# Cross-attention and a routed FFN: each tile's expert read within the product ahead, split weights kept in pieces of 4 KB, and a fourth expert loaded before the expert tiles

### What is the reference?

```python
# x (8, 256, 256), ctx (8, 1601, 256); G = 16 heads, DG = 16; fp32
def xattn(ref_feat, sup_feat, ...):
    sup = relu(sup_feat @ W_fc.T + b_fc)
    ref = relu(ref_feat @ W_fc.T + b_fc)
    q = (ref @ W_q.T + b_q).reshape(bs, N1, G, DG)
    k = (sup @ W_k.T + b_k).reshape(bs, -1, G, DG)
    p = softmax(einsum('bqhd,bkhd->bhqk', q, k) / sqrt(DG))
    out_h = einsum('bhqk,bkf->bhqf', p, sup)
    attn = einsum('bhqf,hjf->bqhj', out_h, Wv).reshape(bs, N1, 256) + b_v
    return ref + attn

def ffn(x, ...):                     # 2048 tokens, 8 experts, top 2, I = 512
    base_y = silu_mul(x @ base_gate_up) @ base_down
    probs = softmax(x @ gate_w)
    w, idx = top_k(probs, 2); w = w / w.sum(-1)
    out = sum over e of comb[:, e] * (silu_mul(x @ expert_gate_up[e]) @ expert_down[e])
    return out + base_y

x = x + xattn(layernorm(x), ctx)
x = x + ffn(layernorm(x))
```

### What was edited?

Four things are changed. TensorE reads a tile's expert and threshold not ahead of its products but behind the third matmul of the products of the tile ahead, and keeps the expert in a register for the down product; from tile 16 on the late loads are waited for as a whole. `w_at` is laid out in pieces of 128 x 1024, each one contiguous block, and an expert is loaded by two transfers whose runs are of 4 KB. A fourth expert is loaded by SyncE behind the first five row loads, where the scattered rows and the ranking's tables lay before, and ScalarE loads four late ones. The splitting of the weights begins three phases later, the filling of the empty slots six phases later, the store of 128 empty rows of `token_sums` moves from the setup to the attention, and the low half of the gate weights is computed behind the second of four steps.

```diff
--- before.py
+++ after.py
...
@@ -232,9 +232,7 @@
                   .then_inc(ones_in, 16)
 
                 sp.dma_start(t.xrest[:, :, :], tokens[:, QT:, :]).then_inc(t.x_rest_in, 16)
-                sp.wait_ge(empty_done, 2)
-                sp.dma_start(acc[N:N + P, :], t.empty[:, 0:D]).then_inc(small_in, 16)
-                sp.wait_ge(small_in, 16 * (len(t.bias_in) + 3))
+                sp.wait_ge(small_in, 16 * (len(t.bias_in) + 2))
                 sp.wait_ge(ones_in, 16)
 
             @block.gpsimd
...
@@ -678,6 +676,8 @@
                 .then_inc(piece_lo_done, 1)
 
         def pool_empty_slots(pool, p):
+            if p == 0:
+                pool.dma_start(sums[N:N + P, :], t.empty[:, 0:D]).then_inc(empty_out, 16)
             pool.dma_start(slot_x.rearrange("(t p) r -> p t r", p=P)[:, SLOT_PART * p:SLOT_PART * (p + 1), :],
                            t.empty[:, :].unsqueeze(1).broadcast_to([P, SLOT_PART, ROW])).then_inc(empty_out, 16)
 
@@ -694,10 +694,9 @@
 
         def sp_store_piece(sp, p):
             e, i = weight_piece(p)
-            cols = slice(i * PIECE, (i + 1) * PIECE)
             sp.wait_ge(piece_lo_done, p + 1)
-            sp.dma_start(w_at[e][:, 0, cols], piece_hi[:, :].bitcast(F32)).then_inc(piece_out, 16)
-            sp.dma_start(w_at[e][:, 1, cols], piece[:, :]).then_inc(piece_out, 16)
+            sp.dma_start(w_at[e, 0, i], piece_hi[:, :].bitcast(F32)).then_inc(piece_out, 16)
+            sp.dma_start(w_at[e, 1, i], piece[:, :]).then_inc(piece_out, 16)
 
         def sp_load_x(sp, b, u_resid):
             unit_out(sp, u_resid)
@@ -835,8 +834,8 @@
                             sp_load_group(sp, *behind(b, g, 2))
                         if last + 1 < PHASES:
                             sp_load_values(sp, *behind(b, g, 1))
-                        if 0 < p <= WEIGHT_PIECES:
-                            sp_store_piece(sp, p - 1)
+                        if 0 < p - WEIGHTS_FROM <= WEIGHT_PIECES:
+                            sp_store_piece(sp, p - WEIGHTS_FROM - 1)
                         if g == 2 and at + 2 < B:
                             sp_load_x(sp, b + 2, body_unit(b, at, 1, "xres", 0))
                         if active(at, g, "p"):
@@ -848,8 +847,8 @@
                         if active(at, g, "v"):
                             cb, c = behind(b, g, 5)
                             sp_store_values(sp, [body_unit(b, at, g, "v", i) for i in range(2)], cb, c)
-                        if p < WEIGHT_PIECES:
-                            sp_load_piece(sp, p)
+                        if 0 <= p - WEIGHTS_FROM < WEIGHT_PIECES:
+                            sp_load_piece(sp, p - WEIGHTS_FROM)
                         if last + 7 < PHASES:
                             sp_load_chunk(sp, p + 7, *behind(b, g, 7))
                         if g == 0 and at > 0:
...
@@ -888,10 +887,10 @@
                             pool_low_x(pool, b + 1)
                         if active(at, g, "fhi"):
                             pool_fc_low(pool, p + 6, c)
-                        if p < WEIGHT_PIECES:
-                            pool_piece(pool, p)
-                        if p < SLOT_PARTS:
-                            pool_empty_slots(pool, p)
+                        if 0 <= p - WEIGHTS_FROM < WEIGHT_PIECES:
+                            pool_piece(pool, p - WEIGHTS_FROM)
+                        if 0 <= p - EMPTY_FROM < SLOT_PARTS:
+                            pool_empty_slots(pool, p - EMPTY_FROM)
                         if g == 0:
                             pool_residual(pool, b, resid_unit(b, at))
 
...
@@ -1105,7 +1107,9 @@
 
 
 WEIGHT_PIECES = (E + 1) * PIECES
+WEIGHTS_FROM = 3
 SLOT_PART = 3
+EMPTY_FROM = 6
 SLOT_PARTS = SLOT_TILES // SLOT_PART
 
 
@@ -1155,23 +1159,26 @@
             def lend(name, shape, dt=F32):
                 return lent.enter_context(nc.sbuf_tensor(name, shape, dt))
 
-            sizes = [T * D, T * ROW, KC * N, KC * N, W2, FT * TW, FT * TW, TW, TW, N] + [T * E] * 6
-            lend("resident", [P, E * W2 - sum(sizes)])
+            lend("resident", [P, (EARLY - 1) * W2])
+            rows = lend("rows", [P, T, ROW])
+            ex, pr, rank, comb, scan0, scan1 = [lend(name, [P, T, E])
+                                                for name in ("ex", "pr", "rank", "comb", "scan0", "scan1")]
+            scan = [scan0, scan1]
+            lt = [lend(f"lt{c}", [E, TW]) for c in range(TC // 2)]
+            lend("unused", [P, W2 - T * ROW - 6 * T * E - TC // 2 * TW])
+            lt += [lend(f"lt{c}", [E, TW]) for c in range(TC // 2, TC)]
             y = lend("y", [P, T, D])
-            rows = lend("rows", [P, T, ROW])
             xh = lend("xh", [P, KC, N], F32R)
             xl = lend("xl", [P, KC, N], F32R)
             wb = lend("wb", [P, W2], F32R)
             hh = lend("hh", [P, FT, TW], F32R)
             hl = lend("hl", [P, FT, TW], F32R)
             sil = [lend(f"sil{i}", [P, TW]) for i in range(2)]
-            lt = lend("lt", [E, N])
-            ex, pr, rank, comb, scan0, scan1 = [lend(name, [P, T, E])
-                                                for name in ("ex", "pr", "rank", "comb", "scan0", "scan1")]
-            scan = [scan0, scan1]
+            used = TC // 2 * TW + T * D + 2 * KC * N + W2 + 2 * FT * TW + 2 * TW
+            if used < (E - EARLY) * W2:
+                lend("rest", [P, (E - EARLY) * W2 - used])
             ranking = lend("ranking", [P, 4, KC * P])
             hf = [lend(f"hf{i}", [P, TW]) for i in range(2)]
-        assert sum(sizes) <= (E - EARLY) * W2
         ends = ranking[0:1, 0:2, :].rearrange("p i n -> p (i n)")[:, 0:SLOT_TILES * E].rearrange("p (n e) -> p n e", e=E)
         below, ones = [ranking[:, 2 + i, 0:P] for i in range(2)]
 
@@ -1252,7 +1259,9 @@
                 eng.wait_ge(s, value)
 
         def load_expert(eng, dst, e, s):
-            eng.dma_start(dst.bitcast(F32), w_at[e].rearrange("p a n -> p (a n)")).then_inc(s, 16)
+            for a in range(2):
+                eng.dma_start(dst[:, a * WE:(a + 1) * WE].rearrange("p (i n) -> p i n", n=PIECE).bitcast(F32),
+                              w_at[e, a].rearrange("i p n -> p i n")).then_inc(s, 16)
 
 
 
@@ -1295,7 +1304,7 @@
                       .then_inc(y_in[c], 16)
                 sp.dma_start(gw[:, :, :], gate_w.rearrange("(k p) e -> p k e", p=P)).then_inc(gw_in, 16)
                 load_expert(sp, wb[:, :], E, wb_in)
-                for e in range(EARLY):
+                for e in range(EARLY - 1):
                     load_expert(sp, wall[:, e * W2:(e + 1) * W2], e, early_in)
 
                 def store_y(c):
@@ -1312,6 +1321,7 @@
                 sp.wait_ge(rows_out, 16 * TOP * T)
                 for n in range(XG):
                     load_rows(n)
+                load_expert(sp, wall[:, (EARLY - 1) * W2:EARLY * W2], EARLY - 1, early_in)
                 store_y(TC - 1)
                 for n in range(XG, SLOT_TILES):
                     load_rows(n)
@@ -1338,9 +1348,10 @@
                     q = slice(c * TQ, (c + 1) * TQ)
                     pool.wait_ge(v_done, c + 1)
                     pool.tensor_tensor(rstd[:, q], vare[:, q], half[:, q], ALU.pow).then_inc(r_done, 1)
-                pool.wait_ge(gwh_done, 1)
-                pool.tensor_tensor(gwl[:, :, :], gw[:, :, :], gwh[:, :, :].bitcast(F32), ALU.subtract)\
-                    .then_inc(gwl_done, 1)
+                    if c == 1:
+                        pool.wait_ge(gwh_done, 1)
+                        pool.tensor_tensor(gwl[:, :, :], gw[:, :, :], gwh[:, :, :].bitcast(F32), ALU.subtract)\
+                            .then_inc(gwl_done, 1)
                 for c in range(POOL_TC):
                     for f in range(FT):
                         shared_product(pool, c, f)
@@ -1473,7 +1484,7 @@
                                        ended[0:1, :].unsqueeze(1).broadcast_to([1, SLOT_TILES, E]), ALU.is_ge))
                 link(dve.tensor_reduce(expert_f[:, :], ends[:, :, :], AX.X, ALU.add))
 
-                link(dve.tensor_scalar(need_f[:, :], expert_f[:, :], EARLY - 0.5, 16.0 * (E - EARLY), ALU.is_ge,
+                link(dve.tensor_scalar(need_f[:, :], expert_f[:, :], EARLY - 0.5, 32.0 * (E - EARLY), ALU.is_ge,
                                        ALU.mult))
                 dve.tensor_scalar(need[:, :], need_f[:, :], 1.0, None, ALU.add).then_inc(late_in, 1)
                 dve.tensor_scalar(expert[:, :], expert_f[:, :], float(E - 1), None, ALU.min).then_inc(expert_done, 1)
...
@@ -1649,7 +1660,8 @@
                 logits(TC - 1)
                 pe.wait_ge(lt_done, TC)
                 for i in range(T):
-                    mm = pe.transpose(py[2][:, i * E:(i + 1) * E], lt[:, i * P:(i + 1) * P], ident[0:E, 0:E])
+                    mm = pe.transpose(py[2][:, i * E:(i + 1) * E], lt[i // TQ][:, i % TQ * P:(i % TQ + 1) * P],
+                                      ident[0:E, 0:E])
                 mm.then_inc(lt_turned, 1)
 
                 def gate_up(c, f):
```

(50 more changed lines are left out.)

### Where does the old version spend its time?

How to read it: one execution, slowest core, us unless ns; L and a number is a source line. 1 busy time by engine, 2 the same in 40 slices (tenths; PEclk the granted TensorE clock), 3 DMA queues, 4 the chain that set the end, 5 groups by cost and what they waited for, 6 DMA issues and landing times. The chain is left out here.

```text
span 1355.5 us, 23330 instructions
## 1 busy us (share of the span) xinstructions
PE 1227.6 (91%) x8526; PEld 918.5 (68%) x8526; DVE 786.1 (58%) x1648; ACT 685.7 (51%) x952; POOL 360.8 (27%) x265
## 2 busy tenths in 40 slices
PE   2799999999999999999999999999679877888884
PEld 2667777777777777777777777655358755777773
DVE  4165677667667666767766767778175322333332
ACT  2426666667666666666766666565442211222221
POOL 2323223322323322332232322100027402222221
PEclk9889999999999999999999999999879898999998
DMA  4566686677765768656776575651192394222223
GB/s 137 168 186 170 219 230 186 173 220 221 215 207 167 213 209 217 176 157 202 211 207 189 153 193 189 159 110 24 48 395 90 112 399 124 44 43 44 44 44 82
DMA packets 154926, 222.85 MB, mean 164 GB/s; under 512 B 65168, under 2 KB 132248, under 8 KB 153600
## 3 DMA queue, kind: packets, MB, share of 16 engines
q1 hardware_dynamic: 145488, 191.13, 49.0%
q0 software_dynamic: 8608, 14.50, 5.2%
q10 hardware_dynamic: 720, 15.73, 2.8%
HBM read 129.63 MB, written 93.58 MB: 165 GB/s over the span
## 5 line engine op out<-in xcount | busy, mean ns | idle before, releaser
L618 DVE TENSOR_REDUCE mx<-side 128x1 f32<-128x400 f32 (+1 forms) x1024 | 534.4, 569 | 139.3 <-PE side L470 130.2
L513 ACT ACTIVATE prob<-st 128x1024 f32<-128x1024 f32 (+1 forms) x416 | 411.6, 1022 | 184.9 <-PE st L491 183.8
L470 PE MATMUL side<-kst,qst 96*128 96x400 f32 (+1 forms) x1024 | 329.5, 382 | 3.6 <-DVE mx L618 2.4
L491 PE MATMUL st<-qst,kst 97*128 97x512 f32 (+1 forms) x832 | 265.3, 402 | 6.3 <-ACT prob L513 3.5
L470 PEld LDWEIGHTS side<-kst,qst 96*128 96x128 f32 x1024 | 189.7, 189 | 114.1 <-issue 37.5
L503 PE MATMUL acc<-prob,v 128*32 128x256 f32 (+1 forms) x3328 | 207.7, 385 | 0.0
L491 PEld LDWEIGHTS st<-qst,kst 97*128 97x128 f32 (+1 forms) x832 | 147.8, 186 | 19.7 <-ACT prob L513 8.9
L650 POOL TENSOR_TENSOR clo<-raw,chi 128x768 fp32r<-128x768 f32 (+1 forms) x32 | 60.9, 1903 | 355.6 <-ACT chi L544 355.6
L503 PEld LDWEIGHTS acc<-prob,v 128*32 128x32 f32 (+1 forms) x3328 | 95.9, 110 | 79.4 <-issue 22.8
L656 POOL TENSOR_TENSOR flo<-fc,fhi 128x768 fp32r<-128x768 f32 (+1 forms) x32 | 61.0, 1905 | 214.7 <-ACT fhi L557 214.7
L1367 POOL DMA_INDIRECT token_sums<-yg,xg x39 | 60.9, 1562 | 209.5 <-DVE yg L1529 174.2
(11 more groups left out here) (186 smaller groups left out, 1653.9 us busy)
## 6 DMA issues: line engine op xcount, KB each, us to landing
kst<-parts_at SPq DMA_DIRECT2D x90, 400.2 KB, 5.8
parts_at<-parts SPq DMA_DIRECT2D x48, 384.0 KB, 6.8
wall<-w_at ACTq DMA_DIRECT2D x5, 3072.0 KB, 25.2
w_at<-piece_hi SPq DMA_DIRECT2D x27, 512.0 KB, 6.5
w_at<-piece SPq DMA_DIRECT2D x27, 512.0 KB, 5.9
v<-v_at SPq DMA_DIRECT2D x32, 408.0 KB
raw<-ctx_t SPq DMA_DIRECT2D x24, 384.0 KB, 5.6
piece<-gate_up SPq DMA_DIRECT2D x18, 512.0 KB, 5.3
```

The lines of the kernel that those rows point to most:

```text
L470: pe.matmul(side[u.bank][:, 0:w], t.qst[0:96, pair, col * P:(col + 1) * P], t.kst[0:96, pair, o:o + w], start=True, stop=True).then_inc(si ...
L491: mm = pe.matmul(into[0:rows, i * 2 * NQ:(i + 1) * 2 * NQ], t.kst[0:97, GP * g + i, s * P:s * P + rows], t.qst[0:97, GP * g + i, :], start ...
L513: act.activation(prob[0:rows, s, :], st[(KT * g + s) % 2][0:rows, :], ACT.Exp, scale=float(DH) ** -0.5).then_inc(exp_done, 1)
L618: dve.tensor_reduce(mx[:, hq, r:r + 1], side[u.bank][:, 0:RANGES[r][1]], AX.X, ALU.max)\
```

### How fast was the old version?

| | before |
|---|---|
| time, median of 3 runs | 1357.54 us (1357.49 to 1358.67) |
| profiled execution's own time | 1357.19 us |
| its span | 1355.5 us |
| PE busy | 1227.6 us (91%), 8526 matmuls |
| DVE, ACT, POOL busy | 786.1 (58%), 685.7 (51%), 360.8 us (27%) |
| queue q10 (the five late experts) | 720 packets, 15.73 MB |
| DMA rate of the two slices of 34 us with most weight loads | 395 and 399 GB/s |

### What was predicted before the run?

TensorE was taken to bound the 39 expert tiles, its idle time being what can be won. Reads 24, stall and clock 14, start 1, less 3 for the fourth expert: 36 us, rounded to 37, giving 1320.5 us, range 1311 to 1334.

### Faster or slower?

Change in run time: -2.7%.

| | before | after |
|---|---|---|
| time, median | 1358.11 us (4 runs) | 1322.83 us (1318.63 to 1325.05, 4 runs) |
| ratio after to before, 95% interval | | 0.9734 (0.9707 to 0.9761) |
| profiled execution's own time, span | 1357.19, 1355.5 us | 1325.05, 1323.3 us |
| PE busy | 1227.6 us (91%) | 1217.8 us (92%) |
| queue q10 (late experts) | 720 packets, 15.73 MB | 3200 packets, 12.58 MB |

The account below looks back on a forecast made before the run.

Parts of the forecast that it names:

- The step of the reads: Between expert tiles: expert and threshold reads moved behind the third of six matmuls are covered nearly whole, about 24 us gained.
- The price of the single read: Ahead of each tile's down product: one register read shows 0.25 us on the weight-load side, 9.7 us in 39.
- The stall at tile 5: TensorE's one 12.4 us stall, with slow scatter and row load, goes through 4 KB pieces and fewer late experts: 12 us.
- That small packets let others through: While late weights stream: 4 KB pieces give small packets their turn sooner; scatter and row load may each fall to some 5 us.
- The fourth expert: Ahead of the first tile: its load starts at 1079.2 us, takes 8 us, first tile near 1088 instead of 1085.1: 3 us lost.
- The clock: Behind the stall in the expert tiles: perhaps 2 us of low clock also go.
- The start: Ahead of the tiles: the shorter setup and the earlier low half of the gate weights give 1 to 2 us.

### Why the time fell by 35 us, and which steps of the prediction missed

**The main cause.** The gain is that TensorE's register reads (a tile's expert and its threshold, from SBUF) no longer stand between two tiles. With the reads alone put back the kernel took 1356.91 us against 1322.83 us, which is 34.1 of the 35.3 us, and against 1357.56 us of the kernel before in the same runs. Between tiles 7 and 38 the gate products are 5.17 us apart instead of 6.13 us. The forecast time, 1320.5 us, lay 2.3 us off, but that was luck: it came out of two misses that cancelled, 10 us too little for the reads and about as much too much for the rest. The sum itself gave 36 us and was rounded up to 37 without a reason.

**The step of the reads: right mechanism, sized too small.** The prediction took the idle time that the waits showed, 0.7 us a gap, and came to 24 us. Measured are 34 us, 0.9 us for each of 38 tiles. The shown idle time leaves out two things: 0.16 us of overlap between the down product and the gate product that the gap breaks up, and 0.09 us that the six matmuls of the gate product take longer behind it (1.49 us against 1.40 us to the next transposes). With one read left ahead of the gate product, tiles were 5.43 us apart, with two 6.12 us, with none 5.13 us; the first read's 0.30 us showed as no idle time at all. Why the gate product is longer behind a read, and why the second read costs more than the first, stays open.

**The price of the single read: a wrong reading that did not enter the sum.** The prediction put 0.25 us on the weight-load side ahead of the down product down to the one read there. The changed kernel has no read there and still shows 8.7 us in 38 such waits, against 9.7 us in 39. With that read put back in eight tiles they were 5.15 us apart: it costs nothing that can be seen in that place, behind the transposes.

**The stall at tile 5: it went, but brought nothing.** The prediction booked 12 us and 2 us of clock, by packets of 4 KB in place of about 22 KB and four late experts in place of five. The size was right: with its low clock the stall had cost 14.2 us in the distances of tiles 4 to 6. It is gone, and in its place the second tile waits 11.0 us, 14.0 us in the distances of tiles 0 to 2. ScalarE stands in its issue of the late weights (L1263) and can't round the second tile's rows (`xgs`, L1608) or take the first tile's activation (L1624). Timeline of ScalarE in the changed kernel (start, us, what, idle time before):

```profile
1087.84 0.38 ACT L1608 ACTIVATE xgs<-py 128x256 fp32r<-128x256 f32 x1 [20.62 <-PE py L1717]
1088.41 15.62 ACTq L1263 DMA_DIRECT2D wall<-w_at  x8
1104.08 0.60 ACT L1624 ACTIVATE sg<-pg 128x512 f32<-128x512 f32 x1 [15.86 <-issue]
1104.57 0.38 ACT L1608 ACTIVATE xgs<-py 128x256 fp32r<-128x256 f32 x1
```

Before, five transfers in runs of 24 KB were issued in 2.57 us. With runs of 24 KB put back in the changed kernel it was 2.08 us for four, the 11 us were gone, a stall of 8.0 us at tile 5 was back, and the time was 1319.89 us, the same within the runs' spread. With the late experts issued by SyncE instead, ScalarE was free, but the rows of tile 5 stood behind the weights on SyncE's queue: 11.3 us, and 1322.68 us. The prediction counted packets and not the issuing engine.

**That small packets let others through was right.** From the issue of the first scatter of the tiles to that of the second, while the weights stream, it was 15.6 us before (the scatter itself 14.8 us). In the changed kernel the timeline of GpSimd shows

```profile
1114.60 1.62 POOL L1378 DMA_INDIRECT token_sums<-yg,xg  x1 [46.38 <-DVE yg L1540]
1123.52 1.58 POOL L1378 DMA_INDIRECT token_sums<-yg,xg  x1 [7.31 <-DMA token_sums<-yg,xg]
```

8.9 us, and with runs of 24 KB put back in the changed kernel

```profile
1096.04 1.62 POOL L1377 DMA_INDIRECT token_sums<-yg,xg  x1 [31.59 <-DVE yg L1539]
1112.21 1.58 POOL L1377 DMA_INDIRECT token_sums<-yg,xg  x1 [14.56 <-DMA token_sums<-yg,xg]
```

16.2 us. The forecast had some 5 us for a scatter and for a load of rows. The Trainium skill, "DMA: Bandwidth & Descriptors", section "Queues, rings and completion order", says that each DMA engine takes turns between its queues and switches only at the end of a packet; the trace agrees in kind, with 8.9 us beside packets of about 4 KB and 16.2 us beside those of 24 KB.

What the small packets are worth at tile 5 the changed kernel can't show: it came so late by ScalarE's 11 us that its rows, issued at 1122.80 us, met hardly any weights (166 GB/s from 1120 to 1125 us, against 396 GB/s in the 5 us before). With one late expert issued behind each of the first four tiles, ScalarE free and the memory still busy, a scatter took 8.8 us, the rows of tile 5 were there 6.3 us after their issue, the rows cost 5.3 us in three small waits, and the kernel took 1314.98 us. So the 11 us were lost to the place of the issue. Of the stall, 12.4 us with five experts in runs of 24 KB, four experts in such runs left 8.0 us and four in spread pieces of 4 KB 5.3 us; what the smaller packets alone took away was not separated from the spreading.

**The fourth expert: its landing was forecast by luck, its price was not.** The forecast had the first gate product at 1088 us, and it came at 1088.82 us. Two terms were off by 5 us each way: the load was issued at 1074.1 us and not at 1079.2 us, and TensorE waited for it until 1087.1 us, 13 us behind its issue where 8 us were forecast from 400 GB/s (the memory moved 299 and 372 GB/s in the two stretches of 5 us from 1075 us on). The price was counted against 1085.1 us, when the shared FFN ended at 1082.0 us. It now ended at 1074.0 us, and the load held TensorE for 13.1 us. Timeline of SyncE's queue:

```profile
1071.79 2.23 SPq L1317 DMA_DIRECT2D xg<-slot_x  x5
1074.06 0.97 SPq L1263 DMA_DIRECT2D wall<-w_at  x2
1075.07 0.49 SPq L1312 DMA_DIRECT2D token_sums<-y  x1
```

Its memory is free only once the rows are scattered. The load also slowed the last store of the shared sums, for which ScalarE's late loads wait. In the chain that ended last (start, us, what):

```profile
1075.07 13.32 DMA token_sums<-y
...
1088.41 0.39 ACTq L1263
```

Before, this store took 2.9 us (1082.51 to 1085.45 us). With the fourth expert moved among the late ones the first tile had no such wait, the store took 3.0 us, and the kernel took 1318.95 us although ScalarE then stood in its issue for 23.9 us. So having four experts in place ahead of the tiles was no gain here.

**The clock.** After the 13.1 us of waiting the granted clock was 0.50 of full speed from 1080 to 1090 us, the lower of its two levels (1.2 GHz), and the first six matmuls of the gate product took 2.92 us against about 1.6 us in later tiles. Behind the second wait it was 2.92 us again. Of the 2 us of clock that the prediction booked as a gain nothing is left. The long wait is not needed for the low level: before, and with the fourth expert moved among the late ones, the clock also fell to 0.50 in the first tile, behind gaps of 0.4 to 2 us.

**The start: undersized.** The store of 128 rows that left the setup freed 5.5 us there, 4.7 us by the attention's end, and with the 2.3 us of waiting for the gate weights' low half the shared FFN ended 8.0 us sooner, where 1 to 2 us were forecast for both. No run put these parts back, so their shares are read from the traces alone.

**The sum.** Forecast: 24 + 14 + 1 - 3 = 36 us. Measured: 34 us by the reads, and about 1 us by all else. In the two traces the 8.0 us gained up to the tiles and the 14.2 us of the old stall stand against 11.7 us lost between the shared FFN's end and the first gate product and 14.0 us lost to ScalarE's issue.

### What carries over to other kernels?

Keep register reads out of the place where one product follows another, and put them inside a stream that is already queued; judge such a gap by the distance of the products' starts, since here its idle time (0.70 us) understated it (0.95 us). When a transfer is cut into more runs, look at the engine that issues it and at what that engine must do next, and spread the issues between its other work, as took the kernel here from 1322.83 to 1314.98 us. Price a load that gates a stage from the moment the changed kernel is ready for it, not from the time of the kernel before, and look at what else waits for the transfers beside it.

### What did the runs show of the hardware that was not expected?

Issuing 12.58 MB in runs of 4 KB by eight transfers held ScalarE for 15.6 us and SyncE for 16.7 us, while four transfers of the same bytes in runs of 24 KB took 2.1 us. The eight issues on ScalarE were not alike: 0.39, 0.50, 0.51, 0.73, 2.43, 3.55, 3.65 and 3.65 us. From the chain that ended last in the changed kernel (start, us, what), the fourth, fifth and sixth:

```profile
1089.90 0.73 ACTq L1263
...
1090.66 2.43 ACTq L1263
...
1093.12 3.55 ACTq L1263
```

The first four took 2.1 us together, the last three 3.6 us each. A transfer is 1.57 MB, which at the 410 GB/s of these stretches takes 3.8 us, so the later issues go at the pace at which the memory takes the earlier ones. Spread over four tiles, the same eight took 0.92, 0.91, 0.92 and 1.95 us by pairs. That the runs already waiting hold the issuer up fits all of this; no run varied their number alone. One register read ahead of a product cost 0.30 us without a row of idle time; two cost 0.99 us.
